# Residual adds as identity matmuls, a chunked second product, later loads and a new step order in a four-layer transformer kernel

### What is the reference?

```python
def _mha(xq, xkv, wq, bq, wk, bk, wv, bv, wo, bo, mask):      # 16 heads of 8
    q, k, v = heads(xq @ wq + bq), heads(xkv @ wk + bk), heads(xkv @ wv + bv)
    score = jnp.einsum('bhqd,bhkd->bhqk', q, k) / jnp.sqrt(jnp.float32(Hd))
    attn = jax.nn.softmax(jnp.where(mask == 0, -jnp.inf, score), axis=-1)
    return jnp.einsum('bhqk,bhkd->bhqd', attn, v) @ wo + bo

# layer 0
sa = _mha(x, x, wq_s, bq_s, wk_s, bk_s, wv_s, bv_s, wo_s, bo_s, tgt_mask)
h = _layernorm(x + sa, ln1_g, ln1_b)
ca = _mha(h, encoder_out, wq_c, bq_c, wk_c, bk_c, wv_c, bv_c, wo_c, bo_c, src_mask)
h2 = _layernorm(h + ca, ln2_g, ln2_b)
ff = jax.nn.relu(h2 @ ff1_w + ff1_b) @ ff2_w + ff2_b          # 128 -> 512 -> 128
x = _layernorm(h2 + ff, ln3_g, ln3_b)
# layer 1: causal attention, attention to the context, feed-forward, no output projection
# layer 2: linear attention: encoder of the context, decoder; feed-forward 128 -> 256 -> 128
# layer 3: two attentions with output projection, then a gated mixture of 8 experts
```

### What was edited?

- In five places (the output projections o0, o1, o4, o5 and the feed-forward ff0) the residual X is added by two matmuls with an identity into the product's PSUM bank, ahead of the product. The VectorE addition is gone, and the norm's statistics and normalisation read PSUM. For o4 and o5 ScalarE copies the sum back to X.
- In the first feed-forward the hidden chunks go through the three ST banks in place of the two W banks. In all feed-forwards the second product is issued chunk by chunk, each after its own relu, in place of one wait for all.
- After a0's keys only weight part 3 is issued; the rows and parts 4, 2, 5, 6 follow after the negatives of a0's last group.
- The semaphore of the normalised tiles is split by stream, and ORDER is another.

The diff, cut to its core (bookkeeping of semaphores and most of ORDER left out):

```diff
-    if kind == "normalise":
-        return {"normed": TT}, []
+        return {f"normed{p['s']}": TT}, []
...
-    norm("n0", "R")
+    norm("n0", "R", of="o0")
...
-    norm("n2", "R", ["ff0", "f1"])
+    norm("n2", "R", ["f1"], of="ff0")
...
-load0 x mb load1 a0w a0q a0ql a0k a0qs0 a0ks0 a0ks1 a0qs1 a0m0/0 a0m0/1 a0m0/2 room1 room2 a0m0/3 a0m1/0 a0m1/1
-masks a0m1/2 a0m1/3 a0m2/0 a0s0 a0n0 a0e0/0 a0e0/1 a0m2/1 a0m2/2 a0e0/2 a0s1 a0m2/3 a0e0/3 a0m3/0 a0m3/1 a0n1 a0e1/0
-a0s2 a0m3/2 a0e1/1 a0n2 a0m3/3 a0v0 a0e1/2 cc mn a0r0 a0e1/3 a0s3 a0n3 a0e2/0 a0e2/1 a0v1 p0 a0e2/2 c a0e2/3 a0r1
...
+load0 load1 room1 x a0w a0q a0ql a0k a0qs0 a0ks0 a0ks1 a0qs1 mb a0m0/0 a0m0/1 a0m0/2 a0m0/3 a0m1/0 a0m1/1 masks
+a0m1/2 a0m1/3 a0m2/0 cc a0s0 a0n0 a0e0/0 a0e0/1 a0m2/1 c a0m2/2 a0e0/2 a0e0/3 a0m2/3 a0m3/0 a0s1 a0s2 a0n1 mn a0e1/0
+a0m3/1 a0m3/2 a0n2 a0e1/1 a0m3/3 a0v0 a0s3 a0e1/2 a0r0 a0n3 a0e1/3 a0e2/0 a0e2/1 a0e2/2 a0v1 p0 a0e2/3 a0e3/0 a0e3/1
...
-                def load_rest(st):
-                    for i in range(FIRST_PARTS, len(MATS)):
-                        load_mats(i)
+                def load_rows():
                     sp.dma_start(ROW[:, :], rows.partition_broadcast(128)).then_inc(rows_loaded, 16)
                     sp.dma_start(FC2B[:, :], fc2_bias).then_inc(rows_loaded, 16)
...
                     if st.name == "a0k":
-                        load_rest(st)
+                        load_mats(3)
+                    if st.name == f"a0n{GROUPS - 1}":
+                        load_rows()
+                        for i in (4, 2, 5, 6):
+                            load_mats(i)
...
+                def add_x(bank):
+                    for t in range(TT):
+                        pe.matmul(bank[:, t * 128:(t + 1) * 128], identf[:, :], X[:, t, :], start=(t == 0), stop=False,
+                                  skip_group_check=True)
...
                 def out_product(st):
+                    if not st.acc:
+                        pe.wait_ge(sem["turned"], st.own["turned"])
+                        times(st.w, OF[st.s], weights(st.wo))
+                        return
+                    for name in ("affined", "summed", "biased"):
+                        if st.own.get(name, 0):
+                            pe.wait_ge(sem[name], st.own[name])
+                    bank = wide(st.w)
+                    add_x(bank)
                     pe.wait_ge(sem["turned"], st.own["turned"])
-                    times(st.w, OF[st.s], weights(st.wo))
+                    for t in range(TT):
+                        last = pe.matmul(bank[:, t * 128:(t + 1) * 128], OF[0][:, t * 128:(t + 1) * 128],
+                                         weights(st.wo), start=False, stop=True, skip_group_check=True)
+                    last.then_inc(wide_full, 1)
...
                 def down(st):
-                    pe.wait_ge(sem["hidden"], st.own["hidden"])
                     bank = wide(st.w)
-                    for t in range(TT):
-                        for c in range(st.chunks):
+                    onto = bool(st.b2) and not st.mask
+                    if onto:
+                        for name in ("affined", "summed", "biased"):
+                            if st.own.get(name, 0):
+                                pe.wait_ge(sem[name], st.own[name])
+                        add_x(bank)
+                    made = by[f"{st.name}u"]
+                    for c in range(st.chunks):
+                        if st.s:
+                            pe.wait_ge(sem["hidden"], made.base.get("hidden", 0) + c + 1)
+                        else:
+                            pe.wait_ge(sem["prob"], made.base["prob"] + c + 1)
+                        for t in range(TT):
                             last = pe.matmul(bank[:, t * 128:(t + 1) * 128], HB[st.s][:, 0, c, t * 128:(t + 1) * 128],
-                                             mat(st.w2, c, 128), start=(c == 0), stop=(c == st.chunks - 1))
+                                             mat(st.w2, c, 128), start=(c == 0 and t == 0 and not onto),
+                                             stop=(c == st.chunks - 1), skip_group_check=True)
                     last.then_inc(wide_full, 1)
...
                 def normalise(st):
-                    src = {"R": R[s], "X": X, "C": C}[st.src]
+                    src = tokens(W[by[st.of].w % 2]) if st.src == "PSUM" else {"R": R[s], "X": X, "C": C}[st.src]
...
-                def out_product(st):
-                    own(st, "affined", "summed", "turned", "biased")
-                    dst = {"R": R[0], "X": X}[st.acc]
-                    dve.tensor_tensor(dst[:, :, :], tokens(wide(st.w)), X[:, :, :], ALU.add) \
-                       .then_inc(sem["residual"], 1)
```

More of the change, by code:

```diff
@@ L194, in uses @@
     if kind == "out_product":
+        if p["acc"] == "X":
+            return {"residual": 1}, [("residual+normed0", 1)]
         if p["acc"]:
-            return {"residual": 1}, [("residual", 1)]
+            return {}, [("normed0", TT)]
         return {}, [(f"centred{p['s']}", 1)]
@@ L199, in uses @@
         return {"residual": 1}, []
+    if kind == "up" and p["s"] == 0:
+        return {"prob": p["chunks"]}, []
     if kind == "up":
@@ L202, in uses @@
     if kind == "down":
+        if p["b2"] and p["mask"]:
+            return {"residual": 1}, [("residual", 1)]
         if p["b2"]:
-            return {"residual": 1}, [("residual", 1)]
+            return {}, [("normed0", TT)]
         return {}, [(f"centred{p['s']}", 1)]
@@ L316, in attention, with norm @@
                 add("values", f"{n}v{e}", needs, attn=n, g=e, mask=mask)
-    def norm(n, src, needs=None, s=0):
+    def norm(n, src, needs=None, s=0, of=None):
+        if of:
+            add("stats", f"{n}s", [of, *(needs or ())], s, src="PSUM", of=of)
+            add("normalise", n, s=s, src="PSUM", of=of)
+            return
         add("stats", f"{n}s", needs, s, src=src)
@@ L388, in program_steps @@
     project("o1", wo="L0_co", bv="L0_cbv", acc="R")
-    norm("n1", "R")
+    norm("n1", "R", of="o1")
     add("turn", "h2", src="XH", dst="XT", g=("L0_g2", "L0_b2"), after=("norm", "n1"))
@@ L437, in program_steps @@
     project("o4", wo="L3_o", bv="L3_bv", acc="X", target=["p4"])
-    norm("n13", "X")
+    norm("n13", "X", of="o4")
     add("turn", "q4", src="XH", dst="XT", g=("L3_g2", "L3_b2"), after=("norm", "n13"))
@@ L442, in program_steps @@
     project("o5", wo="L3_co", bv="L3_cbv", acc="X", target=["p5"])
-    norm("n14", "X")
+    norm("n14", "X", of="o5")
     add("turn", "h3", src="XH", dst="XT", g=("L3_g3", "L3_b3"), after=("norm", "n14"))
@@ L484 @@
 ORDER = """
-load0 x mb load1 a0w a0q a0ql a0k a0qs0 a0ks0 a0ks1 a0qs1 a0m0/0 a0m0/1 a0m0/2 room1 room2 a0m0/3 a0m1/0 a0m1/1
-masks a0m1/2 a0m1/3 a0m2/0 a0s0 a0n0 a0e0/0 a0e0/1 a0m2/1 a0m2/2 a0e0/2 a0s1 a0m2/3 a0e0/3 a0m3/0 a0m3/1 a0n1 a0e1/0
-a0s2 a0m3/2 a0e1/1 a0n2 a0m3/3 a0v0 a0e1/2 cc mn a0r0 a0e1/3 a0s3 a0n3 a0e2/0 a0e2/1 a0v1 p0 a0e2/2 c a0e2/3 a0r1
-a0e3/0 a0e3/1 a0e3/2 a0e3/3 a0v2 a0r2 a0v3 a0r3 a1k o0t o0 n0s n0 n12s h1 a1ks0 a1q f0 a1ql a1ks1 a1qs0 a1qs1 a1m0/0
-room3 a3w a1m0/1 a1m0/2 a1m0/3 a1m1/0 a1m1/1 a1m1/2 a1w a1m1/3 a1s0 a1n0 a1e0/0 a1m2/0 a1m2/1 a1e0/1 a1m2/2 a1m2/3
@@ L490 @@
[L490 to L504, removed]
@@ L505 @@
-a5e0/3 a5m2/3 a5s2 a5n1 a5m3/0 a5m3/1 a5m3/2 a5e1/0 a5n2 a5v0 a5m3/3 a5e1/1 a5e1/2 a5e1/3 a5r0 a5s3 a5n3 a5e2/0
+load0 load1 room1 x a0w a0q a0ql a0k a0qs0 a0ks0 a0ks1 a0qs1 mb a0m0/0 a0m0/1 a0m0/2 a0m0/3 a0m1/0 a0m1/1 masks
+a0m1/2 a0m1/3 a0m2/0 cc a0s0 a0n0 a0e0/0 a0e0/1 a0m2/1 c a0m2/2 a0e0/2 a0e0/3 a0m2/3 a0m3/0 a0s1 a0s2 a0n1 mn a0e1/0
+a0m3/1 a0m3/2 a0n2 a0e1/1 a0m3/3 a0v0 a0s3 a0e1/2 a0r0 a0n3 a0e1/3 a0e2/0 a0e2/1 a0e2/2 a0v1 p0 a0e2/3 a0e3/0 a0e3/1
+a0r1 a0v2 a0e3/2 a0e3/3 room2 room3 a0r2 a0v3 a0r3 a1k o0t o0 n0s n12s n0 h1 a1ks0 a1q a1ql a1ks1 a1qs0 a1qs1 a1m0/0
@@ new lines @@
+a1m0/1 a1m0/2 a1m0/3 a1s0 a3w a1m1/0 a1w f0 a1m1/1 a1n0 a1m1/2 a1m1/3 a1m2/0 a1s1 a1e0/0 a1e0/1 a1m2/1 a1m2/2 a1m2/3
+a1e0/2 a1m3/0 a1n1 a1e0/3 a1e1/0 a1m3/1 a1s2 a1n2 a1m3/2 a1m3/3 a1s3 a1e1/1 a1e1/2 a1v0 a1e1/3 a1r0 a1n3 n12 a1e2/0
+a1e2/1 a1v1 a1e2/2 a1e2/3 a1r1 a1e3/0 a1e3/1 a1e3/2 a1v2 a1e3/3 a1r2 a1v3 a1r3 o1t o1 n1s n1 f1 h2 a3k ff0u ff0 n2s
+n2 x1 f2 m0 k3 a2q a2ql a2k e0 a2l a2qs0 a2ks0 a2ks1 a2qs1 a2m0/0 a2m0/1 a2m0/2 a2m0/3 a2s0 a2w a2m1/0 a2m1/1 a2m1/2
+a2n0 a2z a2m1/3 a2e0/0 a2m2/0 a2m2/1 a2e0/1 a2m2/2 a2m2/3 a2e0/2 a2e0/3 a2m3/0 a2m3/1 a2s1 a2n1 a2s2 a2n2 a2e1/0
@@ new lines @@
+a2v0 a2m3/2 a2e1/1 a2m3/3 a2r0 a2s3 a2e1/2 a2e1/3 a2e2/0 a2n3 a2v1 a2e2/1 lek a2e2/2 a2e2/3 a2r1 p6 a2e3/0 a2e3/1
+a2v2 a2e3/2 a2e3/3 a2r2 a2v3 a2r3 z0 n3s lekv n3 leq y1 nz m1 a3q a3x a3ql a3l f3 a3qs0 a3ks0 leo a3m0/0 a3m0/1
+a3m0/2 a3qs1 a3ks1 a3y let le n6s a3m0/3 a3m1/0 a3m1/1 a3m1/2 a3m1/3 a3s0 a3n0 n6 a3m2/0 a3e0/0 a3m2/1 a3m2/2 a3s1
+a3e0/1 a3m2/3 a3s2 a3m3/0 a3z a3n1 a3e0/2 a3e0/3 a3m3/1 a3m3/2 a3m3/3 a3n2 a3e1/0 a3e1/1 a3v0 f6 a3e1/2 a3s3 a3e1/3
```

(65 more changed lines are left out.)

### What does the profiler show before the change?

The page is one execution under the profiler, slowest core; times in us unless marked ns, Lnnn a source line. Parts: engine busy times, 40 slices in busy tenths (PEclk is TensorE's granted clock), DMA queues, the critical chain, the costliest instruction groups (busy, mean ns, idle before and its releaser), DMA issues. The chain is left out here.

```text
span 303.4 us, 5168 instructions; the slowest of 8 cores (298.4 to 303.4 us)
## 1 busy us (share of the span) xinstructions
PE 246.3 (81%) x1770; PEld 151.5 (50%) x1785; DVE 168.4 (56%) x588; ACT 121.9 (40%) x252; POOL 48.8 (16%) x123
## 2 busy tenths in 40 slices
PE   5886198789799799766987787968997799889995
PEld 2453054455445487434543454535543355377885
DVE  5796015896342885679955465248933784332111
ACT  5554051446433456132571212214671247344451
POOL 7711000311033010111102411120201010000000
PEclk9999669999999999999999999988999779999999
DMA  6169500140000240004000000001400100000000
GB/s 144 43 173 297 202 0 19 34 142 3 2 22 4 46 147 3 0 21 149 3 18 9 2 0 1 0 2 44 150 1 0 28 0 4 0 0 2 0 2 17
DMA packets 10209, 13.15 MB, mean 43 GB/s; under 512 B 1104, under 2 KB 7368, under 8 KB 10056
## 3 DMA queue, kind: packets, MB, share of 16 engines
q1 hardware_dynamic: 10040, 12.79, 14.8%
q10 hardware_dynamic: 144, 0.04, 0.1%
HBM read 10.27 MB, written 0.13 MB: 34 GB/s over the span
## 5 line engine op out<-in xcount | busy, mean ns | idle before, releaser
L1328 ACT ACTIVATE P<-ST 128x512 f32<-128x512 f32 (+1 forms) x96 | 51.9, 583 | 37.4 <-PE ST L1048 17.6
L847 PE MATMUL SA<-max_pick,identb 128*128 128x512 bf16 x145 | 36.8, 379 | 0.5
L1779 DVE TENSOR_REDUCE NEG<-SA 128x2 f32<-128x512 f32 x48 | 29.6, 679 | 1.7 <-PE SA L1002 1.6
L1451 POOL TENSOR_TENSOR RS<-MV,minus_half 128x2 f32<-128x2 f32 x15 | 10.6, 705 | 115.4 <-DVE MV L1601 115.4
L1085 PE MATMUL W<-P,V 128*32 128x256 f32 (+1 forms) x384 | 25.7, 386 | 1.7 <-ACT P L1328 0.9
L1784 DVE COPY OG<-W 128x256 f32<-128x256 f32 x24 | 10.2, 424 | 29.2 <-PE W L1085 29.2
L1030 PE MATMUL ST<-SQ,SK 128*128 128x256 bf16 x96 | 17.6, 281 | 9.1 <-DMA SQ<-MT 8.5
L1775 DVE CUSTOM_DVE_ANT_0 HB<-SA,mask_q 128x256 f32<-128x256 f32 x64 | 22.5, 421 | 1.3 <-PE SA L1002 1.3
L1002 PE MATMUL SA<-PK,PQ 128*128 128x256 bf16 (+1 forms) x96 | 17.2, 279 | 5.9 <-DVE NEG L1779 2.6
L1379 ACT ACTIVATE HB<-ST,COL 128x256 f32<-128x256 f32 x32 | 15.0, 474 | 16.1 <-PE ST L1207 16.1
L1306 ACT ACTIVATE PQ<-W,ones_row 64x512 bf16<-64x512 f32 x20 | 13.6, 682 | 19.4 <-PE W L946 19.2
(11 more groups left out here) (255 smaller groups left out, 432.8 us busy)
## 6 DMA issues: line engine op xcount, KB each, us to landing
EXPERT<-in_expert_mats SPq DMA_DIRECT2D x8, 512.0 KB, 4.6
ROW<-in_rows SPq DMA_DIRECT2D x1, 1796.0 KB
SQ<-Q SPq DMA_DIRECT2D x36, 32.0 KB
MAT<-in_mats SPq DMA_DIRECT2D x2, 512.0 KB, 6.7
MAT<-in_mats SPq DMA_DIRECT2D x1, 768.0 KB, 11.6
MAT<-in_mats SPq DMA_DIRECT2D x1, 704.0 KB, 6.9
SK<-K SPq DMA_DIRECT2D x18, 32.0 KB
MAT<-in_mats SPq DMA_DIRECT2D x1, 516.0 KB, 11.9
```

Source lines behind the costliest of these rows:

```text
L847: pe.matmul(SA[0][:, :], identb[:, :], max_pick[:, :, :].rearrange("p j c -> p (j c)"), start=True, stop=True)
L1328: act.activation(P[:, *probs(st.g, st.k, 0, used)], ST[n % EXP_BANKS][:, 0:used], ACT.Exp, scale=ATTN_SCALE).then_inc(sem["prob"], 1)
L1451: pool.tensor_tensor(RS[s][:, :], MV[s][:, :, 1], minus_half[:, :], ALU.pow) \
L1779: ins = dve.tensor_reduce(dst, tile, AX.X, ALU.max)
```

### What were the times without the change?

| | us |
|---|---|
| median of 3 runs (lowest, highest) | 304.32 (303.36 to 305.8) |
| profiled execution, its own time | 305.23 |
| span of the slowest core in it | 303.4 |
| busy: TensorE matmul / VectorE / ScalarE / GpSimd | 246.3 / 168.4 / 121.9 / 48.8 |
| chain that ended last, share of the span: TensorE / VectorE / issue | 22% / 8% / 7% |

### What did the forecast say?

Bounds: the first attention's wait for row maxima behind loads, and serial chains from product through residual add to norm. Terms: 304.3 - 10.5 + 0.5 + 1 - 2.3 - 1.5 - 0.5 - 0.5 = 290.5, rounded to 291 us; 8 in 10 between 286 and 298.

### Did it help?

The edit saved 3.5% of the run time.

The changed kernel takes 294.08 us (median of four runs, 293.76 to 297.36) against 305.06 us of the kernel before in the same runs (303.36 to 309.25). One run of each kernel (297.36 and 309.25 us) fell into a slower state of the chip and is left out of the ratio: 293.79 against 304.32 us, ratio 0.9654, 95% interval 0.9589 to 0.972, so 10.5 us less. The profiled execution took 293.79 us; its slowest core is core 2.

What follows compares the result with a forecast made beforehand.

Steps and rivals of the forecast that it cites:

- main term: First attention: with the bulk loads issued after the row maxima, the 8.5 us wait and about 2 us of half clock go.
- wait and clock minus 10.5: First attention: minus 8.5 us as the maxima land at once, about minus 2 us more from work at full clock.
- later rows plus 0.5: Bias add on X: it now waits for rows issued near 29 us and ends near 38; 0.5 us given back.
- moved VectorE work plus 1: Mask conversion and doubling of the context move into the stretch where VectorE is the limit: plus 1 us.
- one residual add near minus 0.5: The add before the first norm, one of five of 0.42 us leaving VectorE, together minus 2.3 us with hand-offs.
- the 2 us taken for the half clock: After the wait: 3.42 us of TensorE work at half clock, and two microseconds behind it, run at full clock.
- The 8 us taken for the rows to arrive: Rows issued near 29 us, alone at the queue's head, land after 8 us; in a full queue they took 16.
- The reason given for the wait: First attention: the two 4 KB copies of maxima wait 8.46 us because they are issued behind weight parts and rows.
- five residual adds worth minus 2.3 us: Five adds of 0.42 us leave VectorE; identity matmuls fit into waits TensorE has anyway: minus 2.3 us with hand-offs.
- minus 2 us from starting the second product with the first chunk: Feed-forwards: second product starts with the first chunk, minus 1.5 us in the four-chunk one and 0.5 in the two-chunk one.
- minus 0.5 was forecast: Two-chunk feed-forward: starting the second product with the first chunk gives 0.5 us.
- The order, minus 0.5 us: The new order of steps, counted as minus 0.5 us.

### Why was the prediction right in its main term and wrong in others?

The prediction was 291 us, from 286 to 298; 294.08 was measured, 10.5 us less than before.

- **Main cause, as forecast in effect: the late issue of the bulk loads.** Alone on the kernel before it takes 8.3 us of the 10.5 (296.16 us, ratio 0.9727); taken out of the changed kernel it costs about 7 (301.23 against 294.08). Before, two 4 KB copies of row maxima, needed to go on with the first attention, were issued while 4.8 MB of weights and row constants (1796 KB of rows and five weight parts of 512 to 768 KB) were under way, and TensorE waited 5.3 to 8.5 us on the eight cores, then worked at half clock (granted 0.50 in the 36 to 40 us stretch of the slowest core, 1.00 in the same stretch now). After, the loads start behind those copies and run under work that does not yet need them; the first projection waits at most 0.89 us for the rows.
- **Right sum up to the first norm, by luck.** The terms before the first norm (wait and clock minus 10.5, later rows plus 0.5, moved VectorE work plus 1, one residual add near minus 0.5) made about minus 9.5; the first norm came 8.98 us earlier. But the wait was read as 8.46 us on the slowest core, where the median of the cores is 7.1, and the 1 us given back for moved VectorE work hid most of that. With the loads moved alone the first norm came 8.88 us earlier, 1.8 more than that median, which fits the 2 us taken for the half clock. The moved VectorE work shows no cost of 1 us: with the loads late and the adds on VectorE in both, the first norm stands at 41.33 us in the old order and at 41.09 in the new one. The 8 us taken for the rows to arrive came from no row; from their issue to the add they took 7.2 to 10.0 us.
- **The reason given for the wait held only in part.** The prediction put it down to the place behind the loads in SyncE's queue. With the copies issued by ScalarE, whose queue held nothing else, and the loads as before, the time fell by 1.9 us only, and the copies took 7.6 us from issue to use (9.7 behind the loads, medians of the cores) with the DMA engines at a share of 0.99. So most of the wait comes with the loads' hold on the DMA engines. The Trainium skill's page "DMA: Bandwidth & Descriptors", section "Issuing engines are not separate DMA queues", says that DMAs of all issuing engines run on the same 16 engines and interleave; that run agrees that another issuer does not bring another path. On two cores the trace shows the interleaving at work: four 512-byte packets of the copy follow each other every 0.56 us, which is one 14,368-byte packet of the rows (0.53 us) and one of the copy (0.03). Why already the first packet moves 4.4 to 5.4 us after the issue, where it takes 1.3 with idle engines, is open.
- **Wrong: five residual adds worth minus 2.3 us.** With all five back on VectorE the changed kernel took 293.25 us, no slower than 294.08. Two of the five write the sum back through a 0.38 us ScalarE copy, and the statistics wait for it just as they followed the 0.42 us add, by a semaphore of the program and not by their data. In the four-chunk feed-forward the identity matmuls fit into no wait: TensorE was busy without a gap, so they start the second product 0.44 us later, as much as the add and its hand-off took (0.45). Only the second attention's projection gained, 0.38 us. Against that, the normalisation reads PSUM, 406 ns for a tile against 344 from SBUF; for its two tiles that is 0.12 us, and about 0.12 us each is lost in the feed-forward and in two later attentions behind such a norm, most likely for that.
- **Wrong: minus 2 us from starting the second product with the first chunk.** One wait for all relus in place of one for each chunk gave 294.07 us against 294.08. In the four-chunk feed-forward TensorE issues the whole first product, two filling matmuls whose results no step uses and the identity matmuls first, and all relus are done when the second product's turn comes; only a two-chunk one gains (its stage takes 5.58 us, and 5.95 with one wait; minus 0.5 was forecast). What did shorten the four-chunk one is most likely the three banks of its first product: with the new order alone its stage takes 9.33 us, with order, banks and chunk waits but the adds on VectorE 7.89. Of these 1.44 us the chunk waits can account for some 0.3 at most, as in that kernel the second product starts at 79.52 us and the last relu ends at 79.76. In the traces the first product runs 1.94 us without a gap through three banks, against 2.39 with a wait through two. The banks were not tried alone.
- **The order, minus 0.5 us:** alone it gave 0.7 us (ratio 0.9977, interval 0.9954 to 0.9999), with 1.00 won in the second attention and 0.64 lost in the four-chunk feed-forward.

The prediction was some 3 us too low, most of it by the two wrong terms: behind the first norm 4.3 us were expected of adds, chunks and order, while the stages there gain about 2 us in all.

### What carries over to other kernels?

Look in the trace for a small copy that the compute waits for while the DMA share is near 1, and move the bulk load behind it in time; issuing the copy from another engine gave 1.9 us here where moving the loads gave 8.3. Read such a wait on all cores, not on the slowest alone. An addition moved into TensorE paid here only where TensorE waited just then and where nothing else (a copy back, a slower read from PSUM) took the place of what was removed; waits split by chunk can pay only if the engine reaches them before the last chunk is done.

### What did the runs show of the hardware that was not expected?

- A 4 KB copy from a queue of its own took 7.6 us from issue to use while the loads of another queue kept the DMA engines at a share of 0.99; with the DMA engines idle, a start 2.43 us after the issue shows no wait. Under the loads its first 512-byte packet moved 4.4 to 5.4 us after the issue (1.3 with idle engines), and on two cores the next ones followed at steps of 0.56 us, against 0.53 us for one 14,368-byte packet of the loads.
- A float32 normalisation of 128 x 128 on VectorE took 406 ns from PSUM and 344 ns from SBUF. The Trainium skill's page "VectorE: DVE Perf Modes", section "Why PSUM operands drop a tier", says that an operand in PSUM denies such an instruction its faster float32 mode; the 62 ns agree in direction. The statistics, by contrast, took 288 ns from PSUM and 285 from SBUF.
